# Diagonal matmuls in place of scaled transposes for four states of a scan kernel, and first rows spread by TensorE

**Trace summary.** How to read it: one execution, slowest core, us unless ns; L and a number is a source line. 1 busy time by engine, 2 the same in 40 slices (tenths; PEclk the granted TensorE clock), 3 DMA queues, 4 the chain that set the end, 5 groups by cost and what they waited for, 6 DMA issues and landing times. The chain is left out here.

```text
span 2539.4 us, 35805 instructions; the slowest of 8 cores (2529.6 to 2539.4 us)
## 1 busy us (share of the span) xinstructions
PE 2103.9 (83%) x10569; PEld 1330.7 (52%) x10569; DVE 2191.0 (86%) x2426; ACT 2045.9 (81%) x3966; POOL 1960.8 (77%) x1034
## 2 busy tenths in 40 slices
PE   3788888888888888888888888767888876899999
PEld 1455555555555555555555555544555555544432
DVE  4699999999999999999999999974999999277774
ACT  2889998999899899989998998847989985466660
POOL 0699999999999999999999999973999999200000
PEclk9799999999999999999999999988999998999998
DMA  5666767766776677677766776736666664000000
GB/s 157 149 157 161 165 152 162 169 161 158 166 166 154 160 169 169 154 161 168 169 153 159 168 166 153 165 75 128 154 158 167 159 152 106 9 0 1 1 1 17
DMA packets 80132, 337.55 MB, mean 133 GB/s; under 512 B 10668, under 2 KB 12868, under 8 KB 58948
## 3 DMA queue, kind: packets, MB, share of 16 engines
q1 hardware_dynamic: 79940, 335.26, 56.9%
HBM read 292.24 MB, written 42.99 MB: 132 GB/s over the span
## 5 line engine op out<-in xcount | busy, mean ns | idle before, releaser
L1097 POOL TENSOR_TENSOR hc<-work,bc_ring 128x1024 f32<-128x1024 f32 x640 | 1510.0, 2372 | 93.0 <-DVE work L966 87.1
L966 DVE TENSOR_TENSOR_SCAN work<-work,kept,bank 128x512 f32<-128x512 f32 x805 | 1001.1, 1263 | 78.9 <-issue 78.9
L536 PE MATMUL bank<-ident,hc 128*128 128x128 f32 x5120 | 678.5, 280 | 150.8 <-POOL hc L1097 147.5
L536 PEld LDWEIGHTS bank<-ident,hc 128*128 128x128 f32 x5120 | 589.0, 144 | 239.8 <-POOL hc L1097 190.4
L762 ACT ACTIVATE work<-dt_s,A_s 128x512 f32<-128x512 f32 x920 | 624.4, 714 | 1.6 <-POOL hc L1097 1.1
L1087 POOL TENSOR_TENSOR bp<-dtx,bc_ring 128x512 f32<-128x512 f32 x360 | 462.6, 1285 | 70.8 <-DMA bc_ring<-bc_rows_dram 68.3
L747 ACT ACTIVATE scaled<-dtx_T,B_T 128x256 f32<-128x256 f32 (+1 forms) x1120 | 480.3, 485 | 0.0
L521 PE MATMUL bank<-ident,scaled 128*128 128x128 f32 x2080 | 307.0, 282 | 138.2 <-DVE work L966 99.5
L521 PEld LDWEIGHTS bank<-ident,scaled 128*128 128x128 f32 x2080 | 240.1, 144 | 308.5 <-ACT scaled L747 185.6
L966 DVE TENSOR_TENSOR_SCAN work<-bank,kept,bp 128x512 f32<-128x512 f32 x315 | 399.4, 1268 | 0.0
L772 ACT ACTIVATE bank<-dt_s,A_s 128x512 f32<-128x512 f32 x360 | 244.6, 679 | 83.5 <-DVE work L966 82.5
(11 more groups left out here) (191 smaller groups left out, 2227.1 us busy)
## 6 DMA issues: line engine op xcount, KB each, us to landing
bc_ring<-bc_rows_dram SPq DMA_DIRECT2D x160, 1024.0 KB, 7.6
bc_ring<-bc_rows_dram SPq DMA_DIRECT2D x80, 768.0 KB, 7.0
bc_ring<-bc_rows_dram SPq DMA_DIRECT2D x80, 512.0 KB, 5.0
bc_rows_dram<-xp_rows SPq DMA_DIRECT2D x38, 1024.0 KB, 7.5
XS<-in_x_dram SPq DMA_DIRECT2D x32, 256.0 KB, 7.6
work<-in_x_dram SPq DMA_DIRECT2D x2, 2048.0 KB, 19.4
XO<-in_x_dram SPq DMA_DIRECT2D x1, 2048.0 KB, 9.8
bc_ring<-in_x_dram SPq DMA_DIRECT2D x1, 2048.0 KB, 28.2
```

The lines of the kernel that those rows point to most:

```text
L536: last = mm(y_bank[h][:, b * P:(b + 1) * P], hc[:, g % HRING, h, b * P:(b + 1) * P], ident[:, :], is_transpose=True, start=n == 0 and b == ...
L966: dve.tensor_tensor_scan(slot, decay, update, kept[:, k:k + 1] if t % NJ else zero_c, ALU.mult, ALU.add).then_inc(S["scan_done"], 1)
L1097: TT(hc[:, g % HRING, :, :], work[:, g % WRING, :, :], spread_row(t, c_row(n)).rearrange("p (o c) -> p o c", o=1).to_broadcast([P, HALVES, ...
```

**Starting point.**

- time, median of 3: 2547.65 us (2547.0 to 2547.95)
- profiled execution: 2541.23 us, span 2539.4 us
- TensorE matmul busy: 2103.9 us, 83%
- VectorE busy: 2191.0 us, 86%
- ScalarE busy: 2045.9 us, 81%
- GpSimd busy: 1960.8 us, 77%
- mean granted TensorE clock of the profiled core: 0.961

**Reference program.**

```python
xm = silu(conv(un @ W_in))                  # L = 4096 tokens, E = 256 channels, per batch
dbl = xm @ W_xp[i]
dt = softplus(dbl[..., :R] @ W_dt[i] + b_dt[i])
Bm, Cm = dbl[..., R:R + N], dbl[..., R + N:]        # N = 16 states
dA = exp(dt[..., None] * A)
dBx = dt[..., None] * Bm[:, :, None, :] * xm[..., None]
h_t = dA_t * h_{t-1} + dBx_t                # scan over tokens
y_t = sum_n(h_t[n] * C_t[n])
```

**Change tried.** State 1 goes from mixed to turned, and state 12 from split to mixed: seven turned states and one mixed. For states 1, 6, 7 and 8 ScalarE scales the 128x128 identity by B's column, and TensorE multiplies the transposed dt*x by that diagonal matrix. In the other turned states and the mixed one nothing changes but the places at which ScalarE scales. At a stage's start TensorE spreads rows 0 to 3 (group 0) of the first tile by a matmul with a broadcast column of the identity, and VectorE copies them to their slots; the load of this group from memory falls away.

```diff
-TURNED = (3, 6, 7, 8, 14, 15)
-MIXED = (1,)
+TURNED = (1, 3, 6, 7, 8, 14, 15)
+DIAGONAL = (1, 6, 7, 8)
+MIXED = (12,)
...
 ACT_AT = dict(
-    first_silu=2, first_rows=3,
+    first_silu=0, first_rows=1,
...
-    scaled=(... (10, 14, 0), (10, 14, 1), (11, 14, 2), (11, 14, 3), (11, 15, 0), (12, 15, 1), (12, 15, 2), (13, 15, 3), ...
+    scaled=(... (10, 12, 0), (10, 12, 1), (10, 12, 2), (10, 12, 3), (11, 14, 0), (11, 14, 1), (11, 14, 2),
+            (12, 14, 3), (12, 15, 0), (12, 15, 1), (13, 15, 2), (13, 15, 3), ...
...
 def turn_back(t, n, h):
     for b in range(SUB):
-        last = pe.transpose(ring_bank(t, n, h)[:, b * P:(b + 1) * P],
-                            scaled[:, (k - 1) % SRING, b, h * P:(h + 1) * P], ident[:, :])
+        if n in DIAGONAL:
+            last = mm(ring_bank(t, n, h)[:, b * P:(b + 1) * P], dtx_T[:, t % 2, b, h * P:(h + 1) * P],
+                      scaled[:, (k - 1) % SRING, b, 0:P], start=True, stop=True)
+        else:
+            last = pe.transpose(ring_bank(t, n, h)[:, b * P:(b + 1) * P],
+                                scaled[:, (k - 1) % SRING, b, h * P:(h + 1) * P], ident[:, :])
...
 def scale(t, n, b):
+    if n in DIAGONAL:
+        act.mul(scaled[:, (k - 1) % SRING, b, 0:P], ident[:, :],
+                B_T[:, t % 2, b, row:row + 1]).then_inc(S["scaled"], 1)
+        return
...
 def turned_x(t, i):
     act.wait_ge(S["scaled"], OPEN + max(t - 1, 0) * (NT + NM) * SUB)
+    act.wait_ge(S["turned_back"], OPEN + backs_to(max(t - 2, -1), N - 1))
...
+def first_rows(t, r):                                  # TensorE
+    if r == 0:
+        pe.wait_ge(S["zs_ready1"], OPEN + t + 1)
+        pe.wait_ge(S["rows_ready"], OPEN + t + 1)
...
+    mm(first_bank[r][:, :], ident[0:DT_ROW, r:r + 1].to_broadcast([DT_ROW, P]), xp_rows[0:DT_ROW, :],
+       start=True, stop=True).then_inc(S["first_spread"], 1)
...
 # TensorE, at a stage's start, after step
-    for k in range(TAPS):
-        conv(t0 + 1, 0, k)
-    turn_rows(t0, end)
+    for r in range(BC_ROWS):
+        first_rows(t0, r)
     for i in range(2):
         turn_x(t0, i)
-    for k in range(TAPS):
-        conv(t0 + 1, 1, k)
+    first_copied(s, 2)
+    turn_rows(t0, end)
+    for h in range(HALVES):
+        for k in range(TAPS):
+            conv(t0 + 1, h, k)
+    first_copied(s, 3)
...
 # VectorE, at a stage's start
-    for h in range(HALVES):
-        step_x(t0, h)
+    for r in range(BC_ROWS):
+        if r == 2:
+            for h in range(HALVES):
+                step_x(t0, h)
+        dve.wait_ge(S["first_spread"], OPEN + s * BC_ROWS + r + 1)
+        dve.tensor_copy(spread_row(t0, r), first_bank[r][:, :]).then_inc(S["first_copied"], 1)
...
 # the DMA queue
 def load_bc(t, i):
     if i == 0 and t in FIRST:
-        sp.wait_ge(S["first_stored"], OPEN + 16 * (stage_of(t) + 1))
+        return
```

More of the change, by code:

```diff
@@ L38 @@
              gate=5, step=6, turn_x=9, back=10, out=12, centre=12, var=14, first_sums=3,
-             first_rows=3, first_conv=((4, 0, 0), (4, 0, 1), (4, 0, 2), (4, 0, 3), (4, 1, 0), (4, 1, 1), (4, 1, 2), (4, 1, 3)))
-ACT_AT = dict(first_silu=2, first_rows=3, rows=0, turned_rows=1, sums=2, visit=5, leaky=9, turned_x=9, history=12, square=13, spread=13, rstd=14,
+             first_rows=1, first_conv=((2, 0, 0), (2, 0, 1), (3, 0, 2), (3, 0, 3), (3, 1, 0), (3, 1, 1), (4, 1, 2), (4, 1, 3)))
+ACT_AT = dict(first_silu=0, first_rows=1, rows=0, turned_rows=1, sums=2, visit=5, leaky=9, turned_x=9, history=12, square=13, spread=13, rstd=14,
               scaled=((0, 6, 0), (0, 6, 1), (1, 6, 2), (1, 6, 3), (1, 7, 0), (2, 7, 1), (3, 7, 2), (3, 7, 3), (3, 8, 0),
-                      (4, 8, 1), (10, 14, 0), (10, 14, 1), (11, 14, 2), (11, 14, 3), (11, 15, 0),
-                      (12, 15, 1), (12, 15, 2), (13, 15, 3), (14, 1, 0), (14, 1, 1), (14, 1, 2), (14, 1, 3), (15, 3, 0), (15, 3, 1), (15, 3, 2), (15, 3, 3)),
+                      (4, 8, 1), (10, 12, 0), (10, 12, 1), (10, 12, 2), (10, 12, 3), (11, 14, 0), (11, 14, 1), (11, 14, 2),
+                      (12, 14, 3), (12, 15, 0), (12, 15, 1), (13, 15, 2), (13, 15, 3), (14, 1, 0), (14, 1, 1), (14, 1, 2), (14, 1, 3), (15, 3, 0), (15, 3, 1), (15, 3, 2), (15, 3, 3)),
               visit_scaled=((8, 2), (8, 3)))
@@ L106, in hybrid_kernel @@
         x_loaded = [sem(f"x_loaded{b}") for b in range(NB)]
-        names = """weights_loaded small_loaded folded diagonals first_stored columns_ordered a_ready bn_stat bn_agg bn_ln_done bn_rstd bn_part
+        names = """weights_loaded small_loaded folded diagonals first_spread first_copied columns_ordered a_ready bn_stat bn_agg bn_ln_done bn_rstd bn_part
             leaky_done centred squares_ready var_ready var_ln rstd_ready history_ready normed_ready
@@ L252, in un_at @@
             return un[:, at:at + CH]
+        first_bank = dtx_bank, prep[1], ring[2], prep[0]
         def bc_loaded(g):
@@ L350, in store_bc @@
                     sp.wait_ge(S["rows_ready"], OPEN + t + 1)
[L351 to L358, removed]
                     if t >= 2:
@@ L483, in dbl, with first_copied @@
                     last.then_inc(S["dbl_ready"], 1)
+                def first_rows(t, r):
[3 more added lines that the diff above has]
+                    if r == 2:
+                        pe.wait_ge(S["zs_ready0"], OPEN + t + 1)
+                    if r == 3:
+                        pe.wait_ge(S["normed_ready"], OPEN + t + 1)
+                    mm(first_bank[r][:, :], ident[0:DT_ROW, r:r + 1].to_broadcast([DT_ROW, P]), xp_rows[0:DT_ROW, :],
+                       start=True, stop=True).then_inc(S["first_spread"], 1)
+                def first_copied(s, r):
+                    pe.wait_ge(S["first_copied"], OPEN + s * BC_ROWS + r + 1)
                 def step(t, h):
@@ L694, in rows @@
                         if t in SECOND:
-                            act.wait_ge(S["first_stored"], OPEN + 16 * (stage_of(t) + 1))
+                            act.wait_ge(S["first_spread"], OPEN + BC_ROWS * (stage_of(t) + 1))
                         act.wait_ge(S["step_ready1"], OPEN + t)
@@ L893, in _ @@
                     soft_visit(t0)
-                    turned_rows(t0)
                     decays(t0, 0)
+                    act.wait_ge(S["first_copied"], OPEN + s * BC_ROWS + 1)
                     spread(t0)
@@ L898, in _ @@
                         turned_x(t0, i)
+                    turned_rows(t0)
                     half_decay(t0, 0)
@@ L901, in _ @@
                         decays(t0, n)
+                        for at, of, b in AT["scaled"]:
+                            if at > of and of == n:
+                                scale(t0, n, b)
                     history(t0 + 2)
@@ L904, in _ @@
                     rstd(t0 + 2)
-                    for at, n, b in AT["scaled"]:
-                        if at > n:
-                            scale(t0, n, b)
                     for q in range(COUNT[s]):
@@ L1047, in _ @@
                                           ALU.mult).then_inc(S["diagonals"], 1)
-                    for h in range(HALVES):
-                        step_x(t0, h)
+                    for r in range(BC_ROWS):
+                        if r == 2:
+                            for h in range(HALVES):
+                                step_x(t0, h)
+                        dve.wait_ge(S["first_spread"], OPEN + s * BC_ROWS + r + 1)
+                        dve.tensor_copy(spread_row(t0, r), first_bank[r][:, :]).then_inc(S["first_copied"], 1)
+                    for r in range(BC_ROWS):
+                        dve.wait_ge(S["first_copied"], OPEN + s * BC_ROWS + r + 1)
+                    dve.sem_inc(bc_loaded(t0 * BC_GROUPS)[0], 16)
                     product(t0, 0)
```

**Outcome.** Change in run time: +3.4%.

The changed kernel takes 2639.73 us as the median of six runs, against 2547.65 us before; the ratio, from runs of both kernels on the same chip, is 1.0345 (95% interval 1.0308 to 1.0383). By that ratio it is 88 us slower. The two profiled executions stand at 2641.39 and 2541.23 us. Two of the six runs (2785.91 and 2808.70 us) had a lower granted clock on half of the cores, and the ratio leaves such runs out. The forecast had the side right and the size too small: 42 us, in a range that ended at 2640, just above the median measured.

The account below looks back on a forecast made before the run. The prediction took VectorE's work plus its waits for TensorE to bound the kernel: 2547.65 us, plus 52 over 40 tiles, less 10 for two starts, gives 2590 us, range 2505 to 2640, with a chance of 0.61 for slower.

Parts of the forecast that it names:

- What paces the kernel: Steady stretch: VectorE plus its own waits, 2.1 us a tile at states 6 to 8, sets the pace.
- TensorE's price: States 6, 7 and 8: 1.9 us a diagonal state, 0.9 more each; about 4.4 us between turns against 2.5 of scans.
- The rival: TensorE absorbs its passes in gaps in other states; 40 us off with the starts, 2508 us; chance of faster 0.34.
- the sum for a tile: Steady tile: VectorE's work plus waits, 50.9 to 52.3 us; 51.6 taken, 1.3 more, 52 us over 40 tiles.
- VectorE's own time: Steady tile: 50.3 - 2.4 - 0.7 = 47.2 us, with one product of 0.67 us taken away.
- Waits at states 7 and 8: VectorE in a steady tile: waits 1.9 us at each of these states, 3.7 in all.
- State 1's delay: TensorE's addition at state 1, about 1.4 us, can delay state 6 by up to 1.4 us more.
- The start: Stage's start: TensorE's spreading shortens VectorE's 10.99 us wait for memory by an estimated 5 us, twice.
- ScalarE's narrower scaling: ScalarE in each tile: narrower scaling roughly pays for its extra decay and scaling.
- the extra turned state: Each tile: the change takes one product from VectorE, 0.67 us, and one half product from GpSimd.

**Why the side was right and the size too small.**

The main cause: a transpose of a 128x128 fp32 block is one TensorE instruction and a matmul of it is two, so a diagonal state's eight blocks take 1.95 us in place of 1.04, and they lie where TensorE has no gap for 30 us and VectorE waits for its banks. With only these matmuls turned into single transposes of the scaled identity (which leaves dt*x out of these states), the kernel ran at 0.9905 of the time before; with them it ran at 1.0345. By the Trainium skill, page Perfetto Trace Analysis, Transposes, a logical transpose should be issued as one and not as a standard matmul; the trace agrees, and here it was worth 4.4%.

What paces the kernel. The forecast said that VectorE's work plus its waits sets the tile, and that the waits lie at states 6 to 8. That held, but for 0.75 us at state 3. Between 400 and 1600 us GpSimd waited for scans 44.6 us in 23.8 tiles before, 1.9 a tile, and 128.9 us in 22.6 tiles after, 5.7 a tile, and a tile grew from 50.36 to 53.04 us as VectorE's waits grew from 2.40 to 5.37.

TensorE's price. It was forecast that a diagonal state takes 1.9 us, and that 4.4 us pass from one to the next against 2.5 us of scans. Measured: 1.95, 4.38 and 2.45. The rival, that TensorE takes the instructions in its idle time, fell: doubling the transposes of states 6, 7 and 8 in the kernel before, and nothing else, made a tile 1.5 to 1.7 us longer, though TensorE was idle 8 us of each.

The step that failed is the sum for a tile, 50.9 to 52.3 us, with 51.6 taken, 1.3 more than before. A tile measured 53.04, 2.7 more, outside those bounds. The 1.44 us above 51.6 are 0.54 at states 7 and 8, 0.43 at states 3 and 6, and 0.47 in VectorE's own time:

- Waits at states 7 and 8, forecast 1.9 each and 3.7 in all: measured 1.93 and 2.31. State 8's is longer because 4.66 us, not 4.38, pass on TensorE from state 7's start to state 8's: the step's matmuls and the gather ahead of them take 1.91 and 0.96 us, where the gate's and its gather take 1.72 and 0.87.
- State 1's delay, forecast as up to 1.4 us, all of it at state 6, and then halved by taking the middle, 0.7. Measured, states 3 and 6 wait 1.13 us. 0.75 of it are at state 3, whose banks stand behind state 1's in TensorE's order. State 6 waits 0.38 us, and 0.34 also without a diagonal at state 1: that wait is for its own first bank, now eight instructions, and the forecast had no term for it. With diagonals at 6, 7 and 8 alone a tile took 52.03 us, so state 1 adds 1.0 us.
- VectorE's own time, forecast as 47.2 us: a tile less its waits is 53.04 - 5.37 = 47.7. Before, the same difference is 50.36 - 2.40 = 48.0, so only 0.3 of the 0.67 us for a product was saved. The rows of the tile account for it. The row after a product starts 0.58 us behind the product's start (1102.27 and 1102.85 us), as VectorE's rows overlap. A scan that need not wait starts about 0.09 us before the row ahead has ended (a scan of 1.26 us at 1104.04, the next at 1105.21), and one that waits loses that as well as its idle time. The tile has five waits in place of two, so an estimate from these rows is 0.58 - 3 x 0.09 = 0.3 us. With one instruction a block and two waits the difference was 49.71 - 2.37 = 47.3, the whole product less.

The start. It was forecast to give 5 us at each of two stages, 10 in all. VectorE's first product of a stage came 7.1 us earlier in the first stage (67.28 against 74.40 us) and 7.2 in the second (by its distance from the last work ahead of it), but two scans later VectorE waited 8.56 us for state 1's bank. The first scan of the second tile started at 134.72 us against 135.18, and over the eight cores at 133.7 us on average in both kernels: nothing was left of it. With the new start alone in the kernel before, the time was 1.0024 of before (0.9996 to 1.0052). The forecast priced the wait that went away and no wait behind it, so its 10 us were mis-sized by all or nearly all.

Together: 38 x 2.7 = 102 us and no start, against 52 - 10 = 42 forecast. The profiled executions lie 100 us apart, and the ratio of the runs gives 88.

ScalarE and the states. The forecast gave ScalarE's narrower scaling no worth, and the extra turned state only the products it saves. With all seven turned states transposed at full width the kernel ran at 0.9974 (0.9950 to 0.9997), so the state moves did no harm. It gained nothing on VectorE either: the product saved, about 0.6 us, came back as a longer wait at state 7, 1.64 us against 1.03, as TensorE still stopped 0.40 us for ScalarE's silu. Narrow scaling on top, without the second instruction, took that stop away and gave 0.9905. The change thus bought 0.7% on ScalarE and paid over 4% on TensorE.

**What to carry to other kernels.**

Before moving work to an engine with 15% idle time, look at its timeline in the stretch where the work would go: the price of an instruction there is the time from one bank that another engine waits for to the next, less what that engine has to do between them. Count instructions as the profile issues them (an fp32 matmul shows twice, a transpose once), and follow added work to the banks behind it in the same queue, not only to its own. An earlier start is a gain only if the second and third thing that the stage waits for come earlier too.

**What the runs showed of the hardware.**

- fp32 matmuls with 512 streamed columns took 1.72 us for four instructions (1103.98 to 1105.70 us of the kernel after, granted clock 1.00), 0.43 us each, and two of them are one matmul: 0.86 us for 512 columns, or four cycles a column at the 2.4 GHz level. The Trainium skill, FP8 and Floating Point Precision, TensorE Precision Notes, says that true FP32 takes four passes; the trace agrees in the time and shows it as two instructions.
- A transpose of 128 fp32 columns took 0.11 us in a row of them (eight from 1107.49 to 1108.36 us), and a block by matmul 0.22 us (sixteen instructions from 1105.70 to 1107.49): a factor of 2.1. The Trainium skill, TensorE: Matmul & The Clock Gate, Terms, has transpose mode as four times faster for FP32; here it is about half of that, and the measurement decides.
- The load of the stationary operand is longer for a matmul's instruction than for a transpose's (mean 191 against 141 ns), but hardly shows in their pace: 0.112 us an instruction against 0.109.
